# Attention logits of an edge loop: the linear part of the leaky ReLU as extra columns of the edge matmul, and maximum and vector product in one VectorE instruction

## The diff under test

The leaky ReLU is written as 0.2 x + 0.8 max(0, x). The weights of the edge matmul get two more columns per head, +0.25 and -0.25 times the head's `W_alpha` columns multiplied by `alpha_dot` (computed once, in the preparation phase, by a small matmul). VectorE then takes the maximum with zero of all 72 columns of a tile and multiplies them by a vector (0.8 `alpha_dot`, and 0.8 and -0.8 for the two extra columns) in one instruction over 4 x 72 = 288 columns, and adds up 18 columns of each head. The edge matmul with `W1a` goes from 160 to 168 columns and ScalarE's copy to `av` from 192 to 200.

```diff
--- before.py
+++ after.py
@@ -22,6 +22,9 @@
 D = S + V
 H = 4
 AGG0 = D + 2 * H
+AL = S + 2 * H
+AV0 = AL + V
+AV1 = AV0 + C
 AGG1 = 3 * P
 HALF1 = AGG1 // 2
 OFF = 3.0e38
@@ -305,8 +308,13 @@
                     ch.link(dve.tensor_copy(fix_idx[:, :], lead[:, :]))
 
                     r3, r2 = 3.0 ** -0.5, 2.0 ** -0.5
-                    dve.wait_ge(prod, 1)
+                    dve.wait_ge(prod, 2)
                     ch.link(dve.tensor_copy(wt("W1a", c0=64, c1=96), banks[0][0:V, 0:C]))
+                    heads = wt("W1a", c0=V, c1=V + AL).rearrange("p (h c) -> p h c", h=H)
+                    for i in range(2):
+                        ch.link(dve.tensor_scalar(heads[:, :, 16 + i], banks[1][0:V, 0:H], (0.25, -0.25)[i], None,
+                                                  ALU.mult))
+                    ch.link(dve.tensor_scalar(wt("adot"), wt("adot"), 0.8, None, ALU.mult))
                     ch.wait()
                     ch.link(dve.tensor_scalar(wt("W1a")[32:64], wt("W1a")[32:64], r3, None, ALU.mult))
                     for rows_ in (wt("W1b")[0:32], wt("W1b")[64:96], wt("W1c")[0:32]):
@@ -346,6 +354,7 @@
                     pe.wait_ge(wload, 160)
 
                     pe.matmul(banks[0][0:V, 0:C], wt("WvT"), wt("Wg"), start=True, stop=True).then_inc(prod, 1)
+                    pe.matmul(banks[1][0:V, 0:H], wt("WaT"), wt("adiag"), start=True, stop=True).then_inc(prod, 1)
 
 
         with ExitStack() as ph:
@@ -626,9 +635,9 @@
         tabs = [sb(f"tabs{k}", [P, 512]) for k in range(3)]
         prods = [sb(f"prods{k}", [P, 512]) for k in range(3)]
         st2 = [sb(f"st2_{k}", [P, 512]) for k in range(3)]
-        lg = sb("lg", [P, TG, S])
+        lg = sb("lg", [P, TG, AL])
         th = [sb(f"th{i}", [P, TG, V]) for i in range(2)]
-        av = [sb(f"av{i}", [P, TG, 192]) for i in range(2)]
+        av = [sb(f"av{i}", [P, TG, AV1]) for i in range(2)]
         gate = sb("gate", [P, TG, C])
         a_e = [sb(f"a_e{i}", [P, 16]) for i in range(2)]
         late_Y = [sb(f"late_Y{i}", [P, TG, 6]) for i in range(4)]
@@ -738,17 +747,15 @@
                     q, y = m.slot % 2, late_Y[m.slot]
                     dve.wait_ge(stage1_out, 4 * (m.n + 1))
 
-                    a = ch.link(dve.scalar_tensor_tensor(out=lg[:, :, :], in0=av[q][:, :, 0:S], scalar=0.2,
-                                                         in1=av[q][:, :, 0:S], op0=ALU.mult, op1=ALU.max))
-                    b = ch.link(dve.tensor_tensor(comp(vlin, 0), rep(av[q][:, :, D:192], 2, 3), yx(y, 1), ALU.mult))
-                    ch.wait(a)
-                    a = ch.link(dve.tensor_tensor(lg[:, :, :], lg[:, :, :], rep(wt("adot"), 1, TG), ALU.mult))
+                    a = ch.link(dve.scalar_tensor_tensor(out=lg[:, :, :], in0=av[q][:, :, 0:AL], scalar=0.0,
+                                                         in1=rep(wt("adot"), 1, TG), op0=ALU.max, op1=ALU.mult))
+                    b = ch.link(dve.tensor_tensor(comp(vlin, 0), rep(av[q][:, :, AV0:AV1], 2, 3), yx(y, 1), ALU.mult))
                     need(dve, diffed, m.n - 1)
                     ch.wait(a)
                     dve.tensor_reduce(a_e[q][:, :], lg[:, :, :].rearrange("p t (h c) -> p (t h) c", h=H), AX,
                                       ALU.add).then_inc(logit, 1)
                     ch.wait(b)
-                    b = ch.link(dve.tensor_tensor(vlin[:, :, :], vlin[:, :, :], av[q][:, :, S:D], ALU.add))
+                    b = ch.link(dve.tensor_tensor(vlin[:, :, :], vlin[:, :, :], av[q][:, :, AL:AV0], ALU.add))
                     dve.wait_ge(gated, m.n + 1)
                     need(dve, staged2, m.n)
                     need(dve, scaled2, m.n)
@@ -895,7 +902,7 @@
                             act.wait_ge(stage1, 4 * f.n + (j + 1))
                             o = banks[3 + j % 2]
                             act.activation(th[q][:, j, :], o[:, 0:V], ACT.Tanh, scale=0.5)
-                            act.activation(av[q][:, j, :], o[:, V:288], ACT.Copy).then_inc(stage1_out, 1)
+                            act.activation(av[q][:, j, :], o[:, V:V + AV1], ACT.Copy).then_inc(stage1_out, 1)
                         if early:
                             one_scaled_by_y0(stg[0], e, Y[g.slot], j, scaled1)
                     if front:
@@ -1000,9 +1007,10 @@
                                 need(pe, stage1_out, 4 * f.n + j - 1)
                             o = banks[3 + j % 2]
                             e = slice(P * j, P * j + P)
-                            pe.matmul(o[:, 0:160], prods[0][0:V, e], wt("W1a"), start=True, stop=True)
-                            pe.matmul(o[:, 160:224], prods[1][:, e], wt("W1b"), start=True, stop=True)
-                            pe.matmul(o[:, 224:288], prods[2][:, e], wt("W1c"), start=True, stop=True)\
+                            c = V + AL
+                            pe.matmul(o[:, 0:c], prods[0][0:V, e], wt("W1a"), start=True, stop=True)
+                            pe.matmul(o[:, c:c + 64], prods[1][:, e], wt("W1b"), start=True, stop=True)
+                            pe.matmul(o[:, c + 64:c + 128], prods[2][:, e], wt("W1c"), start=True, stop=True)\
                                 .then_inc(stage1, 1)
                     if tail:
                         pe.wait_ge(eq_made, t.n + 1)
@@ -1893,7 +1901,16 @@
         return o
     parts["WvT"] = scalar_rows(Wsv).T
     parts["Wg"] = L0["Wg"]
-    parts["W1a"] = np.concatenate([scalar_rows(Wsv), z(96, 32), scalar_rows(Wal)], axis=1)
+    parts["WaT"] = scalar_rows(Wal).T
+    adot = L0["alpha_dot"].reshape(H, 16)
+    parts["adiag"] = z(64, H)
+    by_head = z(96, AL).reshape(96, H, 18)
+    by_head[:, :, :16] = scalar_rows(Wal).reshape(96, H, 16)
+    adot_row = np.ones((H, 18), f32)
+    adot_row[:, :16], adot_row[:, 17] = adot, -1.0
+    for h in range(H):
+        parts["adiag"][16 * h:16 * h + 16, h] = adot[h]
+    parts["W1a"] = np.concatenate([scalar_rows(Wsv), z(96, 32), by_head.reshape(96, AL)], axis=1)
     parts["W1b"], parts["W1c"] = vector_rows(Wvv), vector_rows(Wvv, Wvv[:64])
     parts["W2a"] = scalar_rows(Wsl)
     parts["W2b"], parts["W2c"] = vector_rows(Wvl), vector_rows(Wvl, Wvl[:64])
@@ -1901,7 +1918,7 @@
     parts["r2"][:96, 0] = np.concatenate([L0["w2_ss"][:32], L0["w2_vv0"], L0["w2_ss"][32:]])
     parts["r2"][:, 1] = np.concatenate([L0["w2_vv1"], L0["w2_vs"]] * 2)
     parts["r2"][:, 2] = np.concatenate([L0["w2_vv1"], L0["w2_vs"], L0["w2_sv"]])
-    parts["adot"] = np.broadcast_to(L0["alpha_dot"].reshape(1, 64), (P, 64))
+    parts["adot"] = np.broadcast_to(adot_row.reshape(1, AL), (P, AL))
     po = z(160, 160)
     po[:64, :64] = L0["Wps"]
     for x in range(3):
```

## The program it belongs to

```
a = (m1_s @ W_alpha).reshape(e, H, AS_)          # H = 4 heads, AS_ = 16 columns each
a = jnp.where(a > 0, a, 0.2 * a)                 # leaky ReLU
a = jnp.sum(a * alpha_dot, axis=-1, keepdims=True)
amax = jax.ops.segment_max(a, dst, num_segments=n)
ex = jnp.exp(a - amax[dst])                      # softmax over the edges of a node
...
val_s = m1_s @ Ws_val
val_v = jnp.einsum('ecx,cd->edx', m1_v, Wv_val)
```

## Baseline

| | |
|---|---|
| median of 3 runs | 9644.29 us (9642.92 to 9651.67) |
| profiled execution, its own time | 9656.92 us |
| its span in the trace | 9655.1 us |
| granted TensorE clock, mean | 0.906 of full speed |
| busy share of the span: TensorE / VectorE / ScalarE / GpSimd | 81% / 85% / 64% / 72% |
| the same from 2,000 to 6,000 us, inside the first edge loop | 86% / 99% / 81% / 81% |
| granted clock from 2,000 to 6,000 us | 0.96 |

### Profiler output for the unedited kernel

How to read it: one execution, slowest core, us unless ns; L and a number is a source line. 1 busy time by engine, 2 the same in 40 slices (tenths; PEclk the granted TensorE clock), 3 DMA queues, 4 the chain that set the end, 5 groups by cost and what they waited for, 6 DMA issues and landing times. The chain is left out here.

```text
span 9655.1 us, 210338 instructions
## 1 busy us (share of the span) xinstructions
PE 7781.2 (81%) x44834; PEld 6117.1 (63%) x45249; DVE 8198.7 (85%) x20796; ACT 6189.2 (64%) x18922; POOL 6920.8 (72%) x5685
## 2 busy tenths in 40 slices
PE   0838888888888888888888888499888888888845
PEld 0527777777777777777777777344455555555535
DVE  2559999999999999999999999555788888888845
ACT  2428888888888888888888888322555555555521
POOL 0478888888888888888888888341677777777756
PEclk9999999999999999999999999655888998999977
DMA  5324444444444444444444444311777887888753
GB/s 191 102 74 107 108 108 107 109 107 108 109 107 109 108 107 110 107 108 108 107 110 107 108 109 107 94 51 32 229 252 255 260 259 255 262 255 256 255 144 95
DMA packets 1028439, 1374.36 MB, mean 142 GB/s; under 512 B 258787, under 2 KB 714726, under 8 KB 1026342
## 3 DMA queue, kind: packets, MB, share of 16 engines
q0 software_dynamic: 268480, 460.88, 19.8%
q1 hardware_dynamic: 416998, 440.01, 15.7%
q10 hardware_dynamic: 342912, 472.92, 13.6%
HBM read 843.14 MB, written 529.96 MB: 142 GB/s over the span
## 5 line engine op out<-in xcount | busy, mean ns | idle before, releaser
L693 POOL DMA_INDIRECT feat_d<-dst_table,e_pack x1664 | 2445.1, 1469 | 507.0 <-issue 507.0
L1570 POOL DMA_INDIRECT m_gs<-conv_table,m_pack x1664 | 1810.4, 1088 | 804.9 <-issue 590.8
L693 POOL DMA_INDIRECT feat<-src_table,e_pack x1664 | 1995.0, 1199 | 516.6 <-issue 501.1
L1681 PE MATMUL bank<-m_mid,m_eq 128*128 128x384 f32 x3328 | 1394.5, 570 | 0.0
L1681 PEld LDWEIGHTS bank<-m_mid,m_eq 128*128 128x128 f32 x3328 | 693.3, 219 | 533.0 <-issue 279.8
L943 PE MATMUL bank<-ha,eq 128*128 128x164 f32 x3328 | 646.0, 343 | 397.6 <-issue 395.2
L1020 PE MATMUL bank<-ident,stg 128*128 128x128 f32 (+1 forms) x4992 | 743.8, 308 | 265.2 <-DVE stg L733 265.2
L914 ACT ACTIVATE st<-bank 128x512 f32<-128x512 f32 (+1 forms) x1248 | 668.6, 592 | 421.1 <-PE bank L1020 343.0
L1003 PE MATMUL bank<-W,prods 96*128 96x160 f32 x3328 | 841.1, 334 | 64.4 <-ACT av L898 55.7
L1653 ACT ACTIVATE m_mid<-m_u,m_pack 128x64 f32<-128x64 f32 x1664 | 442.5, 336 | 696.7 <-DVE m_u L1611 664.6
L1644 ACT ACTIVATE m_orow<-bank 128x384 f32<-128x384 f32 x1664 | 718.0, 484 | 263.5 <-PE bank L1681 254.9
(11 more groups left out here) (300 smaller groups left out, 20858.8 us busy)
## 6 DMA issues: line engine op xcount, KB each, us to landing
agg<-m_orow ACTq DMA_DIRECT2D x832, 384.0 KB
agg<-orow ACTq DMA_DIRECT2D x416, 336.0 KB
e_drow<-in_dst_flat SPq DMA_DIRECT2D x416, 256.0 KB
m_drow<-in_dst_flat SPq DMA_DIRECT2D x416, 256.0 KB
e_xs<-rbf_parts SPq DMA_DIRECT2D x832, 48.0 KB
m_xs<-rbf_parts SPq DMA_DIRECT2D x832, 48.0 KB
feat<-src_table,e_pack POOLq DMA_INDIRECT x1664
feat_d<-dst_table,e_pack POOLq DMA_INDIRECT x1664
```

The source lines that it names most:

```text
L693: pool.indirect_dma_start(out=out[:, j, 0:D], out_offset=None, in_=table, in_offset=bass.IndirectOffsetOnAxis(ap=idx[s][:, col + j:col + j ...
L1570: pool.indirect_dma_start(out=gs[s][:, j, :], out_offset=None, in_=conv_table, in_offset=bass.IndirectOffsetOnAxis(ap=idx[s][:, j:j + 1], ...
L1681: pe.matmul(banks[3 + j][:, 0:AGG1], eq[t.slot][:, j, :], mid_[t.slot][:, j, :], start=True, stop=True).then_inc(summed, 1)
```

## Expected

VectorE's gapless row was taken to bound the first edge loop: 0.36 us less times 416 groups gives 150 us, cut to 140 us for TensorE's holds, off 9644. Forecast 9505 us, range 9475 to 9610 us.

## On the chip

The edit saved 1.2% of the run time.

The median went from 9643.60 us (4 runs, 9633.74 to 9651.67) to 9532.32 us (4 runs, 9517.90 to 9546.32): 111 us less, a ratio of 0.9881 with a 95% interval of 0.9867 to 0.9895. The profiled execution took 9546.32 us.

The account below looks back on a forecast made before the run.

Parts of the forecast that it names:

- VectorE sets the pace: First edge loop: VectorE's instructions follow without a gap, one group takes 13.07 us, only 14.2 us of waits in 4,000 us.
- The saving of a step: First edge loop, VectorE's four logit instructions: 1.56 us become about 1.20 us, 0.36 us less per group.
- The extra columns: Edge matmul and ScalarE copy, eight more columns each: no cost put down, as these engines wait for VectorE in every group.
- Where TensorE already holds VectorE up, a little is lost: First edge loop: part of the 150 us saving is lost there, so 140 us is taken off.
- The saving of the first loop: First edge loop: 0.36 us times 416 groups, 150 us, taken as 140 us off the whole kernel's 9644 us.
- The strongest counter-case: Addition of gathered rows: if they need all 3.11 us, saving becomes a wait, 9650 us; chances: same 0.10, slower 0.04.

## Looking back

### Why the prediction was right in its cause, and where it missed

The main cause of the 111 us is that VectorE's row of instructions sets the pace of the first edge loop and got 0.40 us shorter in each common step: 13.06 us before, 12.67 us after, in some 350 of 415 steps (a step runs from one head sum to the next; the others took over 13.25 us). It is shown by the trace and by two runs. With a second, unused head sum of 430 ns in each step the changed kernel took 13.03 us a step and 0.9993 (0.9981 to 1.0005) of the time before. And a kernel with VectorE's former instructions, eight unread columns in the edge matmul and unused columns behind the weights had GpSimd's gathers as short as the changed kernel (1102 and 1104 ns for the second table, 1471 ns before) and their lead over VectorE at least as long, and still took 13.05 us a step and 0.9995 (0.9985 to 1.0005) of the time: the shorter gathers were not the cause.

- VectorE sets the pace, with no gap in its row but a few waits for transposes: right. Those waits are the only ones that the traces show before and after, 18.1 and 46.8 us between 700 and 5,900 us.
- The saving of a step, forecast as 0.36 us: right in kind and a little too small. The distance from the start of the first logit instruction to the start of the one behind the head sums fell from 1.56 to 1.18 us. The separate multiplication took 0.44 us of it, as forecast; the two wider instructions took 0.03 us more each and not 0.04 us. The rest of the step went from 11.51 to 11.49 us, and the whole step fell by 0.40 us. Times 415 steps that would be 164 us.
- The extra columns fall to engines that wait for VectorE in every group: right for the first loop, though before the change the trace shows TensorE waiting for VectorE's staged values in 251 of some 298 steps and not in all (190 us from 2,000 to 5,900 us). With the columns alone, read by nobody, the loop took 5445.9 us where it took 5445.6 us; the matmul rose from 334 to 340 ns and the copy from 322 to 329 ns.
- Where TensorE already holds VectorE up, a little is lost, put at some 10 us: the mechanism was right and the term too small. In 66 steps the granted clock fell to its lower level (0.51 over 3.5 us in one of them) as TensorE came to the transposes of the staged values (in that one, twelve of them took 2.66 us; in a step without the lower clock, 1.51 us). These steps took 13.48 us, against 13.45 us for the long steps before the change: they gained nothing, which is 66 x 0.40 = 26 us. In 45 other steps the clock fell some 2 us earlier, TensorE's waiting time made up for it, and the step kept its 12.67 us. VectorE's row got shorter, so the same late transposes made it wait up to 0.8 us where it had waited up to 0.4 us. With a third of the mid group's transposes left out, the wait fell to 16.5 us and the loop by another 27 us.
- The saving of the first loop was taken off the whole time, with nothing put down for the rest of the kernel: this step missed. The first loop gained 135.6 us in the traces and the kernel 111 us; the traced second loop, with unchanged code, took 22 us more. That loop took 2432 to 2462 us in four traces with the buffers on their former offsets and 2443 to 2484 us in four with shifted ones; the ranges overlap, so most of this may be scatter. Part of it may be the place of the buffers: the change makes the weights 464 bytes a partition wider, and with 12 more unused columns, 512 bytes in all, the ratio was 0.9864 (0.9848 to 0.9880) and not 0.9881 (0.9867 to 0.9895); for the extra columns alone it went from 1.0024 (1.0012 to 1.0036) to 0.9995 (0.9985 to 1.0005). The runs with and without the unused columns were on different chips, and no trace shows such a cost in the second loop: this stays open.
- The strongest counter-case, that the saving would turn into a wait for the gathered rows: it did not happen. In the changed kernel the addition of the gathered rows waits for them in the loop's first two steps alone, as it did before. GpSimd got ahead instead: a group's last gather now ends some 12.4 us before the addition of its rows where it ended 3.11 us before it, and GpSimd waits for VectorE's addition (184 us from 2,000 to 5,900 us) and for the next indices (146 us). How much of the 3.11 us was spare stays open. In the two steps that did wait, the rows came 3.0 to 3.4 us after the last gather's end, and in the fourth step of the changed kernel they were there after 1.75 us.

The kernel took 27 us more than the 9505 us of the forecast, inside the range. The larger saving of a step (0.40 in place of 0.36 us) took 14 us off, TensorE's long steps put 16 us on, and some 25 us came from outside the loop. That the first two nearly cancel is luck.

### What to carry to other kernels

Where one engine's row has no gaps, a change is worth the distance between starts that it removes, times the steps in which nothing else is waiting just behind: count apart the steps in which the lower TensorE clock falls on work that this engine waits for (66 here, of 113 falls), as they gained nothing. Compare the length of the loop in the trace with the change of the whole time before explaining either; here 136 us of the loop arrived as 111 us. When constants are added to a shared tile, run once with unused columns that put the buffers behind it back on their former offsets.

### What the runs showed of the hardware

The length of GpSimd's row gathers was not fixed. Before the change the trace shows no wait of GpSimd for VectorE in the loop, yet the same gathers that took 0.96 us each at the start of the loop, where VectorE was busy for 0.7 of 10 us, took between 0.96 and 2.58 us in the common step, in nearly the same pattern every step. The mean for the second table was 1471 ns before, 1104 ns after, and 1523 ns with one further reduction. It does not go by VectorE's instructions alone: with those of the kernel before, eight unread columns in the edge matmul and 512 more bytes of weights a partition, it was 1102 ns. In these four kernels a group's last gather ended 3.11, 12.4, 5.97 and 14.2 us ahead of the addition, so other gathers met other instructions. The rows would fit something that the two engines share, but no run here takes it apart. The Trainium skill, page "SBUF — State Buffer", section "Who interferes with whom", states that a VectorE instruction with two SBUF inputs contends with a GpSimd instruction that reads SBUF. The multiplication that the change removed had two such inputs; but the further reduction has one, and the kernel with 1102 ns still has the multiplication, so these means neither show that rule nor refute it.

The granted TensorE clock fell to its lower level 127 times in the first loop before the change, 113 times after it, and 185 times with a third of the mid group's transposes left out (mean clock of the loop 0.96, 0.96 and 0.94), so less work of TensorE in a step did not bring a higher clock. What a fall cost depended on its place in the step: after the change the 66 that began 0.7 to 1.3 us ahead of a head sum made the step 13.48 us long, and the 45 that began 2.7 to 3.2 us ahead left it at 12.67 us.
